# The latent attention's keys turned by a DMA transfer in place of TensorE transposes and ScalarE copies

## What was changed

After the low parts of a batch are made, the sync queue issues one transposing transfer of the whole `kk` of that batch (128 x 1536 float16, 384 KB) to `kT`. The TensorE transposes, the ScalarE copies out of bank 7 and the waits on them are gone. `kk` gets 128 partitions in place of 125 (the rest is zeroed once by GpSimd, at the start), and a block of `kT` is 128 columns wide in place of 126. The transfer stands in the queue behind the spreading of the batch's queries and ahead of the denominators of the batch two before. `high` on ScalarE and the low parts on GpSimd now wait for the transfer of two batches before.

```diff
-            kk = sb("kk", [KP, 2, KT, 2 * DC], F16, c=main)
+            kk = sb("kk", [P, 2, KT, 2 * DC], F16, c=main)
@@ sync queue, body of batch b, behind the loads of Q2
+                        sp.wait_ge(kl_made, b + 1)
+                        sp.sem_inc(turn_begun, 1)
+                        sp.dma_start(kT[:, par], kk[:, par].rearrange("p t d -> p (t d)"),
+                                     transpose=True).then_inc(kT_in, 16)
                         if past(b, 2):
                             spread_reciprocals(b - 2)
@@ gpsimd, at the start
+                    nc.gpsimd.memset(kk[96:P], 0.0).then_inc(rests_zeroed, 1)
+                    pool.wait_ge(rests_zeroed, 1)
@@ gpsimd, before the low parts
-                            pool.wait_ge(kT_done, (b - 1) * NTURN)
+                            pool.wait_ge(kT_in, 16 * (b - 1))
@@ tensor
-                    def turn(b, par, c):
...
-                                ins = nc.tensor.transpose(
-                                    bank[rows, n * KS:n * KS + KP],
-                                    kk[:, par, tt, rows], id16[0:KP, 0:KP])
-                        ins.then_inc(kT_done, 1)
@@ tensor, denominators
-                        pe.wait_ge(kT_made, min(b + 1, B - 1) * NTURN + 2 if isinstance(b, int)
-                                   else b * NTURN + (NTURN + 2))
+                        if past(b, 1):
+                            pe.wait_ge(den_kept, b)
@@ tensor, body
                             if g == 0:
-                                pe.wait_ge(kT_made, b * NTURN + 1)
+                                pe.wait_ge(kT_in, 16 * b + 16)
                                 pe.wait_ge(spread[par], 4 * half_count(b, par))
-                            if g == 2:
-                                pe.wait_ge(kT_made, b * NTURN + 2)
...
-                            if g == 0:
-                                turn(b, par, 1)
-                            if g == 2 and live(b + 1, B):
-                                turn(b + 1, (par + 1) % 2, 0)
@@ scalar
-                    def evacuate(b, par, c):
...
-                        nc.scalar.activation(
-                            kT[:, par, 8 * c:8 * c + n, 0:KP],
-                            ps[:, 7, :].bitcast(F16)[:, 0:n * KS].rearrange(
-                                "p (n k) -> p n k", n=n)[:, :, 0:KP], ACT.Copy).then_inc(kT_made, 1)
```

More of the change, by code:

```diff
@@ L24 @@
 MAGIC = 12582912.0
-KS = 126
+KS = 128
 KT, KP = 12, 125
@@ L2348, in halves @@
             def halves(par, low):
-                return kk[:, par, low:KT:2, :]
+                return kk[0:KP, par, low:KT:2, :]
             def paired(a):
@@ L2369, in latent_attention @@
             rD, pv = sb("rD", [P, 8 * T], c=main), sb("pv", [P, 8 * T], c=main)
-            pv_kept, turn_begun = sem("context_kept"), sem("key_turns_begun")
+            pv_kept, rests_zeroed, turn_begun = (
+                sem("context_kept"), sem("row_rests_zeroed"), sem("key_turns_begun"))
             DR = 8 * T // DC
@@ L2393, in latent_attention @@
             raw_in = [sem("even_rows_loaded"), sem("odd_rows_loaded")]
-            kv_made, kT_done, kT_made = sem("kv_made"), sem("kT_done"), sem("kT_made")
+            kv_made, kT_in = sem("kv_made"), sem("keys_turned")
             rotated, kh_made, kl_made = sem("rows_rotated"), sem("kh_made"), sem("kl_made")
@@ L2401, in latent_attention @@
                 sem("good_reduced"), sem("good_counted"))
-            NTURN = 2
             def past(i, least=0):
@@ L2524, in queries_of @@
                             ins.then_inc(q_done, 1)
-                    def turn(b, par, c):
-                        pe.wait_ge(kl_made, b + 1)
-                        if c == 1:
-                            pe.wait_ge(kT_made, b * NTURN + 1)
[L2532 to L2539, removed]
-                                ins = nc.tensor.transpose(
-                                    bank[rows, n * KS:n * KS + KP],
-                                    kk[:, par, tt, rows], id16[0:KP, 0:KP])
-                        ins.then_inc(kT_done, 1)
                     def values(b, par, tt):
@@ L2587, in body @@
                                 queries_of(g)
-                            turn(0, 0, 0)
                             queries_of(NG - 1)
@@ L2652, in high @@
                         if past(b, 2):
-                            act.wait_ge(kT_done, (b - 1) * NTURN)
+                            act.wait_ge(kT_in, 16 * (b - 1))
                         nc.scalar.activation(halves(par, False), paired(rot[:, par]),
@@ L2682, in body @@
                                 keep_queries(g)
-                            evacuate(0, 0, 0)
                             keep_queries(NG - 1)
@@ L2699, in body @@
                                                  ACT.Exp, scale=1.0 / QSCALE).then_inc(exp_done, 1)
[L2700 to L2703, removed]
+                            if n == 3 and live(b + 1, B):
+                                high(b + 1, (par + 1) % 2)
                             if n == 7 and live(b + 1, B):
@@ L2707, in body @@
                                 keep_denominators(b - 1)
-                            if n == 10 and live(b + 1, B):
-                                evacuate(b + 1, (par + 1) % 2, 0)
                     over_tiles(act, body, 1, n=B)
```

## The computation

```python
q_hk = (hidden_q @ Wq.T).reshape(b, s, H, K)            # 16 heads
q_big = jnp.einsum('bshk,hkq->bshq', q_hk, w_kc_q)
kv_rope = kv_c * cos[None] + _rotate_half(kv_c) * sin[None]
q_r = jnp.einsum('bshq,hqr->bhsr', q_big, W_qr)
k_r = jnp.einsum('bld,hdr->bhlr', kv_rope, W_kr)
attn = jax.nn.softmax(jnp.einsum('bhsr,bhlr->bhsl', q_r, k_r), axis=-1)
ctx_c = jnp.einsum('bhsl,bld->bhsd', attn, kv_rope)
```

## Baseline

| | before |
|---|---|
| median of 3 executions (lowest, highest) | 1810.41 us (1806.88, 1813.82) |
| the profiled execution, and its span | 1810.28 us, 1808.4 us |
| busy share of the span: PE, DVE, ACT, POOL | 79%, 75%, 58%, 36% |
| first and last start of a score matmul | 355.1 us, 952.1 us |
| from one batch's first scores to the next's, at 563.33 us | 18.74 us |
| DMA share of the window 540 to 620 us | 0.22 |

### One profiled run, no edit

One profiled execution on the slowest core, in us unless ns is written; L12 is line 12 of the kernel. 1 busy time (PEld: TensorE's weight loads), 2 busy tenths in 40 slices (PEclk: granted clock), 3 DMA queues, 4 the chain that ended last, 5 costly groups with the idle time before them and its releaser, 6 DMA issues. The chain is left out here.

```text
span 1808.4 us, 40154 instructions
## 1 busy us (share of the span) xinstructions
PE 1437.5 (79%) x13869; PEld 923.1 (51%) x13884; DVE 1355.3 (75%) x2397; ACT 1053.4 (58%) x1793; POOL 649.9 (36%) x655
## 2 busy tenths in 40 slices
PE   1777776899999999999997745973778589855992
PEld 0455553444444444444445634972666457634891
DVE  6888875699888888888876783448898546676674
ACT  1777763576777777777772343543677355445461
POOL 1122213164564655546420234652333100037241
PEclk9556655999999999999998766996999689958996
DMA  6940000112212122221210243542000100034335
GB/s 137 331 145 1 1 1 35 38 36 53 67 48 69 50 59 60 48 70 49 65 28 7 66 126 125 172 139 70 2 1 0 23 5 1 1 95 139 107 101 163
DMA packets 106684, 123.65 MB, mean 68 GB/s; under 512 B 23793, under 2 KB 87865, under 8 KB 106451
## 3 DMA queue, kind: packets, MB, share of 16 engines
q1 hardware_dynamic: 96691, 98.88, 19.6%
q0 software_dynamic: 7776, 21.28, 3.3%
q10 hardware_dynamic: 2112, 2.10, 0.4%
HBM read 66.85 MB, written 40.30 MB: 59 GB/s over the span
## 5 line engine op out<-in xcount | busy, mean ns | idle before, releaser
L2782 DVE TENSOR_TENSOR lat_dsum<-lat_dsum,lat_Pb 125x896 f32<-125x896 f32 x320 | 467.2, 1460 | 77.1 <-ACT lat_Pb L2697 68.3
L2697 ACT ACTIVATE lat_Pb<-banks 125x896 f32<-125x896 f32 x384 | 329.0, 926 | 138.3 <-PE banks L2575 112.5
L2553 PE MATMUL banks<-lat_Pb,lat_kv 125*64 125x448 f32 x1536 | 306.5, 541 | 0.0
L2575 PE MATMUL banks<-lat_Q,lat_kT 64*125 64x448 f16 x2304 | 258.1, 359 | 4.2 <-DVE lat_QT L2743 1.3
L2575 PEld LDWEIGHTS banks<-lat_Q,lat_kT 64*125 64x125 f16 x2304 | 142.0, 133 | 148.5 <-issue 66.2
L2553 PEld LDWEIGHTS banks<-lat_Pb,lat_kv 125*64 125x64 f32 x1536 | 100.6, 137 | 146.4 <-issue 138.3
L2492 POOL TENSOR_TENSOR lat_kk<-lat_rot,lat_kk 125x768 f16<-125x768 f32 x32 | 65.8, 2056 | 278.7 <-ACT lat_kk L2654 278.7
L3121 POOL DMA_INDIRECT sent_outputs<-moe_yb,moe_yidx x98 | 95.5, 975 | 115.8 <-ACT moe_yb L3380 100.9
L3259 PE MATMUL banks<-moe_w2d,moe_gT 88*128 (+3 forms) x780 | 101.4, 281 | 18.7 <-DVE moe_gT L3598 14.9
L3259 PEld LDWEIGHTS banks<-moe_w2d,moe_gT 88*128 88x128 f16 (+1 forms) x780 | 76.4, 101 | 32.0 <-issue 21.7
L3586 DVE COPY moe_xTb<-banks 128x1024 f16<-128x1024 f16 x49 | 33.9, 691 | 78.1 <-PE banks L3226 78.1
(11 more groups left out here) (449 smaller groups left out, 3123.3 us busy)
## 6 DMA issues: line engine op xcount, KB each, us to landing
lat_Q<-lat_QT SPq DMA_DIRECT2D x128, 112.0 KB, 3.4
moe_xb<-sent_rows SPq DMA_DIRECT2D x49, 257.0 KB, 2.8
lat_raw<-in_ctx_dram SPq DMA_DIRECT2D x32, 375.0 KB
sent_rows<-zero SPq DMA_DIRECT2D x1, 7453.0 KB, 38.3
lat_rD<-lat_reciprocals SPq DMA_DIRECT2D x62, 112.0 KB, 2.7
moe_arena<-sent_outputs SPq DMA_DIRECT2D x12, 512.0 KB, 6.8
sent_rows<-zero SPq DMA_DIRECT2D x1, 5140.0 KB, 54.4
sent_outputs<-zero SPq DMA_DIRECT2D x1, 4096.0 KB, 39.4
```

Of the source, the lines that this page charges most:

```text
L2553: ins = nc.tensor.matmul(ps[u * DC:(u + 1) * DC, 6, 0:8 * T], kv[:, par, tt, :], Pb[:, tile_slot(tt, par), u, :], start=tt == 0, stop=tt = ...
L2575: ins = nc.tensor.matmul(ps[0:KP, n % 3 * 2 + q, 0:8 * T], kT[rows, par, 2 * pair + low, 0:KP], Q2[rows, par, w, 8 * u:8 * u + 8, :].rearr ...
L2697: nc.scalar.activation(Pb[:, slot:slot + 2, u, :], ps[0:KP, n % 3 * 2:n % 3 * 2 + 2, 0:8 * T], ACT.Exp, scale=1.0 / QSCALE).then_inc(exp_d ...
L2782: ins = nc.vector.tensor_tensor(dsum[:, par], dsum[:, par], Pb[:, tile_slot(tt, par)], ALU.add)
```

## A guess before measuring

The prediction took TensorE to bound the loop: 0.7 us a batch saved, 22 us over 32 batches, gave about 1788 us, and 2 us for delays VectorE's idle time doesn't take made 1790 us, range 1774 to 1880.

## Measured

Run time stayed within half a per cent, up by 0.37%.

| | before | after |
|---|---|---|
| median of 34 executions each | 1812.8 us | 1820.76 us |
| the profiled execution, and its span | 1810.28 us, 1808.4 us | 1817.5 us, 1815.7 us |
| first to last start of a score matmul | 355.1 to 952.1 us: 597.0 | 359.5 to 961.9 us: 602.4 |
| row statistics to first score matmul | 66.90 us | 69.22 us |
| batch undisturbed by waits | 18.73 us | 18.12 us |

The kernel got slower by a little: the ratio to the kernel before is 1.0037, with a 95% interval of 1.0024 to 1.005. The sum was 1790 us.

A forecast was written before the change was run, and what follows sets the result against it.

The forecast's parts named there:

- The sum: Whole kernel: about 22 us less over 32 batches gives about 1788 us, plus 2 us left for delays: 1790 us.
- TensorE bounds the loop, and the transposes taken off it save 0.7 us a batch: Loop: TensorE busy 79.76 of 80 us; removing its transposes saves 0.7 us a batch, 22 us over 32 batches.
- The transfer of 384 KB lands in about 5 us and is never waited for: Between GpSimd's low parts and the next batch's scores: estimated 5 us, with 10.4 us available, or 9.7 in a shorter batch.
- A slow transfer: Transfer before next scores: at 12.5 us, +65 us, 1875 us; at 16 us, 1980 us; "quite possible", slower kernel 0.36.
- The denominators' load, now behind the transfer, shifts the reciprocals: Sync queue: load of about 3 us behind the transfer moves the reciprocal from 578.15 to near 579.6 us.
- VectorE has 13% of idle time, 2.5 us a batch, which takes most of what comes late; 2 us in all remain: VectorE in each batch: 2.5 us idle absorbs most of the later reciprocals and DRAM way; 2 us in all allowed.

## Review

### Why the prediction was wrong

The main cause: VectorE's sums of the exps became the bound. TensorE's batch shrank from 18.73 to 18.12 us, VectorE, whose sums were stretched by GpSimd's work beside them, could not follow: in two batches running it was busy for 18.6 us each. TensorE stood for its sums for about 20 us over the loop, with five falls of its clock to 1.2 GHz in place of one. With the sums taken over half of the columns, in the old kernel and in the new, the old one took 1804.4 us and the new one 1789.7; with full sums it was 1812.8 and 1820.8.

- *TensorE bounds the loop, and the transposes taken off it save 0.7 us a batch.* Right in kind, a little large: an undisturbed batch went from 18.73 to 18.12 us, 0.61 us less. With the sums over half of the columns the loop's scores took 592.0 us in the old kernel and 572.6 in the new.
- *The transfer of 384 KB lands in about 5 us and is never waited for.* Right: 3.9 us at the median, and TensorE didn't wait for it. A slow transfer was named as the strongest way to a slower kernel, and it wasn't the way.
- *The denominators' load, now behind the transfer, shifts the reciprocals.* No: VectorE never stood before a reciprocal in the loop. With the load issued ahead of the transfer the new kernel took 1822.5 us, where it had taken 1820.8.
- *VectorE has 13% of idle time, 2.5 us a batch, which takes most of what comes late; 2 us in all remain.* This is the step that failed: where 2 us were put down, the loop lost 24.8. The idle time was read as room, as if 69 us of work in 80 were a fixed amount, and whether this work fits into the shorter batch was not asked. It isn't fixed. A sum takes 1.09 us with no GpSimd operation beside it and mostly 1.77 or about 2.5 us beside one. GpSimd works about 10 us in a batch. In the old kernel's undisturbed batches VectorE worked for 7.3 to 8.7 us of these, and stood idle beside the rest; in the new kernel's it was 8.9 to 10.3 us, but for one batch with 7.6. Less of the idle time fell beside GpSimd's work, and more of the sums were stretched. VectorE's busy time rose from 69.17 to 75.01 us in the same 80 us, and of the 352 sums in the loop 78 took over 2.2 us, in place of 53. With two of GpSimd's four rows operations left out of the new kernel, a mean sum fell from 1.574 to 1.454 us, the waits were gone, and it took 1789.8 us; the old kernel with the same cut took 1804.7.
- *What the shortfall costs.* Nothing was put down for TensorE's clock. After five of the eight waits of over 2 us the granted clock fell to the lower level, 1.2 GHz, for 3.4 us, and 24 score matmuls took 4.08 us in place of 2.73. A fall makes its batch some 1.4 us longer, on top of the wait.
- *The start of the loop* was left out of the sum too. The zeroing of the new partitions ran on GpSimd beside VectorE's first normalisations, which took 3.59 us in place of 1.38, and put the loop off by 2.3 us. Zeroed later, the stretch came back to 66.93 us.

The balance, from the profiles: with no waits for sums the loop takes 592.0 us in the old kernel and 572.6 in the new (both with the sums over half of the columns; with two of GpSimd's rows operations left out instead they take the same), 19.4 less. It was 597.0 and 602.4. So waits and clock took 5.0 us before and 29.8 after. Of these, 20.0 are TensorE's own standing before the denominators and five falls of 1.4 us are 7; the other 2.8 lie in the same batches and their neighbours, a few tenths of a us each. 24.8 more lost against 19.4 gained make the loop 5.4 us longer, and the start's 2.3 us bring it to 7.7, beside 8.0 between the medians.

The Trainium skill's "SBUF — State Buffer", section "SBUF: two separate sides", says that VectorE and GpSimd share one pair of ports as an exclusive lock, among others for VectorE operations with two SBUF inputs beside a GpSimd operation that reads SBUF, and that DMA has ports of its own. The traces agree: sums stretched only beside GpSimd's work, and the 16 sums that had the transfer beside them and no GpSimd operation took 1.08 us, like all others alone.

What stays open: which event starts VectorE's lag in a given batch, since its waits for the context, the late rows and the stretch can follow from each other. The rows' loads stand in the sync queue behind VectorE's reciprocals: in 400 to 900 us GpSimd waited for them for 34.9 us in the new kernel, for 5.0 in the old, not at all in either with the sums over half of the columns, and for 9.8 in the new one with less rows work, where TensorE waited for no sum. So late rows come with the lag and mostly go with it; whether they also feed it, by moving GpSimd's work beside other sums, no run shows. Only the outcome was tested, by taking away sums and rows work.

### What to carry to other kernels

Before work is taken off the busiest engine, ask what the next one does in the shorter period, and don't take its busy share for a fixed load: where its operations are stretched by a neighbour, the same program costs more in less time. Look at whom it waits for; time in hand that it spends waiting for the engine you relieve is not all room. And test a relief together with a cut of the next bound in both kernels: the pair says whether the gain is there and withheld, as here, or was never there.

### What the runs showed of the hardware

A transposing transfer of 128 x 1536 float16 numbers from SBUF to SBUF took 1.5 us of the sync queue and landed in 3.9 us, faster than the 5 us estimated from plain transfers. It came with many small packets: those under 512 bytes went from 23,793 to 73,969 in the whole kernel, about 1,570 for each of the 32 transfers, and VectorE's sums beside it were not slowed. The Trainium skill's "VectorE: DVE Perf Modes", section "The three transpose paths", gives 1309 ns for one 128x128 block of bf16 by this way, which for the twelve blocks one after another would be an estimate of 15.7 us; measured for the twelve in one transfer were 3.9 us, so the figure doesn't add up block by block.

Even a plain zeroing on GpSimd, which reads nothing, went with a stretch of VectorE's normalisations from 1.38 to 3.59 us for four, all of it in the first, which took 2.63 us in place of 0.41 and ended 0.15 us behind the zeroing.
